# Attention sums of even and odd heads: masked additions and a shuffle on VectorE, or one copy and four transfers between tiles

## The edit

V is interleaved with ones, and so the rows of a block alternate between numerators and sums. For even heads the numerators are on even rows, for odd heads on odd rows. ScalarE copies the whole bank once to a new tile `sums`. SyncE then issues four transfers from `sums`: the numerators go to `num` on the same rows, the sums to `den` on the neighbouring rows. VectorE has the reciprocal and the product left; it does them one step later than before (n % 3 == 1 in place of 0). The rows of `w_o` are loaded in the order that fits, in eight transfers in place of four. TensorE waits for the copy, not for the additions, before it writes the bank again.

```diff
+    sums = place("sums", [P, 2, S], F32, 4)
...
+            def place_sums(g):
+                sp.wait_ge(a_sums, g + 1)
+                if g >= 1:
+                    sp.wait_ge(a_norm, g)
+                for u in range(2):
+                    sp.dma_start(den[u:P:2, :], sums[1 - u:P:2, u, :]).then_inc(n_in, 16)
+                    sp.dma_start(num[u:P:2, :], sums[u:P:2, u, :]).then_inc(n_in, 16)
...
             constant_rows(2)
+            place_sums(0)
             for h in range(2):
                 q_to_dram(2, h)
                 q_to_rows(2, h)
+            place_sums(1)
+            place_sums(2)
             sp.wait_ge(a_st, 2 * NU)
             constant_rows(3)
             for h in range(2):
                 q_to_dram(3, h)
                 q_to_rows(3, h)
+            for g in range(3, NO * B - 1):
+                place_sums(g)
             sp.wait_ge(a_st, 2 * NU * B)
             sp.dma_start(d_part, spill_d).then_inc(d_refilled, 16)
+            place_sums(NO * B - 1)
...
-            def even_heads(g):
+            def copy_sums(g):
                 act.wait_ge(a_pv, g + 1)
                 if g >= 1:
-                    act.wait_ge(a_norm, g)
-                for dst, m in ((num, 4), (den, 5)):
-                    nc.scalar.activation(dst[:, :], sums_bank(g)[:, 0:S], ACT.Copy, scale=pmask[:, m:m + 1])\
-                        .then_inc(a_even, 1)
+                    act.wait_ge(n_in, 64 * g)
+                nc.scalar.copy(sums[:, :, :], sums_bank(g)[:, :].rearrange("p (u q) -> p u q", u=2))\
+                    .then_inc(a_sums, 1)
...
-                    nc.vector.tensor_copy(vp[:, b % 3, :, u, u * HD:(u + 1) * HD],
+                    nc.vector.tensor_copy(vp[:, b % 3, :, u, u:2 * HD:2],
...
-            def odd_heads(g):
-                dve.wait_ge(a_even, 2 * g + 2)
-                for dst, m in ((num, 5), (den, 4)):
-                    nc.vector.scalar_tensor_tensor(out=dst[:, :], in0=sums_bank(g)[:, S:2 * S],
-                                                   scalar=pmask[:, m:m + 1], in1=dst[:, :],
-                                                   op0=ALU.mult, op1=ALU.add).then_inc(a_odd, 1)
             def normalise(g):
-                dve.wait_ge(a_odd, 2 * g + 2)
-                st.did(nc.vector.stream_shuffle(den[:, :], den[:, :], [(r + HD) % (2 * HD) for r in range(2 * HD)]))
-                st.wait()
+                dve.wait_ge(n_in, 64 * (g + 1))
...
-                    if n % 3 == 2 and g >= 1:
-                        odd_heads(g - 1)
-                    if n % 3 == 0 and g >= 2:
+                    if n % 3 == 1 and g >= 2:
                         normalise(g - 2)
...
             normalise(NO * B - 2)
-            odd_heads(NO * B - 1)
...
                 if g >= 2:
-                    pe.wait_ge(a_odd, 2 * g - 2)
+                    pe.wait_ge(a_sums, g - 1)
```

More of the change, by code:

```diff
@@ L271, in macaron_block @@
         a_pv = sem("all_keys_times_v")
-        a_even = sem("even_heads_taken")
-        a_odd = sem("odd_heads_added")
+        a_sums = sem("sums_copied")
+        n_in = sem("sums_placed")
         a_norm = sem("attn_normed")
@@ L402, in _ @@
             for m in range(4):
-                sp.dma_start(wo[32 * m:32 * m + 32, :, :], wo_rows[m]).then_inc(aw_in, 16)
+                for s in range(2):
+                    sp.dma_start(wo[32 * m + s:32 * m + 32:2, :, :], wo_rows[m, s * HD:(s + 1) * HD])\
+                        .then_inc(aw_in, 16)
             for n in (1, 2):
@@ L814, in _ @@
                     if n % 3 == 2 and g >= 0:
-                        even_heads(g)
+                        copy_sums(g)
                     between(b, n)
@@ L818, in _ @@
             silu(2, 0)
-            even_heads(NO * B - 1)
+            copy_sums(NO * B - 1)
             h_high(2, 0)
@@ L1049, in partition_masks @@
                                                ALU.logical_shift_right))
-                st.did(nc.vector.tensor_scalar(pid[:, 3:4], pid[:, 0:1], 31, 4, ALU.bitwise_and,
-                                               ALU.logical_shift_right))
                 st.wait()
@@ L1054, in partition_masks @@
                 st.did(nc.vector.tensor_copy(pmask[:, 7:8], pair))
-                st.did(nc.vector.tensor_copy(pmask[:, 5:6], pid[:, 3:4]))
                 st.wait()
-                for col, src, value in ((0, 6, 0.0), (1, 6, 3.0), (2, 7, 8.0), (3, 7, 9.0), (4, 5, 0.0)):
+                for col, src, value in ((0, 6, 0.0), (1, 6, 3.0), (2, 7, 8.0), (3, 7, 9.0)):
                     st.did(nc.vector.tensor_scalar(pmask[:, col:col + 1], pmask[:, src:src + 1], value, None,
@@ L1578, in _ @@
                 if j == 3:
-                    pe.wait_ge(aw_in, 16 * 12)
+                    pe.wait_ge(aw_in, 16 * 16)
                     pe.wait_ge(w_zeros, 2)
```

## The computation

```python
x = x + 0.5 * ffn(layernorm(x))
# attention of h = layernorm(x)
qkv = h @ Wqkv                       # 32 query heads of 16, one key and one value of 16
scores = jnp.einsum('bqhd,bkd->bhqk', q, k) * scale
scores = jnp.where(causal[None, None], scores + alibi[None], NEG_INF)
probs = jax.nn.softmax(scores, axis=-1)
attn = jnp.einsum('bhqk,bkd->bqhd', probs, v).reshape(B, S, H)
x = x + attn @ Wo
x = x + 0.5 * ffn(layernorm(x))
```

## Where the time went without the edit

| what | value |
|---|---|
| time, median of 3 (lowest, highest) | 606.83 us (606.17, 609.52) |
| the profiled execution: its own time | 611.16 us |
| the profiled execution: its span | 609.4 us |
| TensorE matmul busy | 551.7 us (91%) |
| VectorE busy | 336.6 us (55%) |
| ScalarE busy | 159.8 us (26%) |
| GpSimd busy | 88.6 us (15%) |
| granted TensorE clock, mean | 0.983 |
| chain of waits, by engine | TensorE 51%, VectorE 16%, ScalarE 1% |

### Its profile

The page is one execution under the profiler, slowest core; times in us unless marked ns, Lnnn a source line. Parts: engine busy times, 40 slices in busy tenths (PEclk is TensorE's granted clock), DMA queues, the critical chain, the costliest instruction groups (busy, mean ns, idle before and its releaser), DMA issues.

```text
span 609.4 us, 7322 instructions
## 1 busy us (share of the span) xinstructions
PE 551.7 (91%) x2808; PEld 414.9 (68%) x2808; DVE 336.6 (55%) x681; ACT 159.8 (26%) x286; POOL 88.6 (15%) x115
## 2 busy tenths in 40 slices
PE   1399899999989999959798989879999999999997
PEld 1278677778878777637575445347688887888885
DVE  6796999868141245486668699796111345111112
ACT  1242322321111011233444454554011112111110
POOL 5677000000230000011122232321000000000000
PEclk9999899999999999979899999999999999999999
DMA  7589211069435574202765000002970001000001
GB/s 225 153 259 302 72 53 43 13 144 433 181 69 136 107 88 52 39 1 59 117 118 93 5 1 2 5 1 70 312 223 1 0 2 50 20 1 1 0 1 69
DMA packets 40554, 53.61 MB, mean 88 GB/s; under 512 B 10732, under 2 KB 28246, under 8 KB 39864
## 3 DMA queue, kind: packets, MB, share of 16 engines
q1 hardware_dynamic: 35680, 42.23, 27.2%
q0 software_dynamic: 2656, 10.57, 5.4%
q10 hardware_dynamic: 2184, 0.35, 0.3%
HBM read 36.86 MB, written 16.07 MB: 87 GB/s over the span
## 4 chain that ended last, share of the span: by engine, by line
PE 51%; DVE 16%; issue 1%; ACT 1%; ACTq 1%; DMA 0%
PE bank L1361 25%; PE bank L1381 12%; DVE nm L1119 5%; PE bank L1413 4%; DVE den L1178 3%; PE bank L1443 2%; PE bank L1438 1%; PE bank L1486 1%; PE bank L1506 1%; PE bank L1472 1%; PE bank L1331 1%; DVE xn L880 1%; PE bank L1394 1%; DVE x L962 1%; PE bank L1398 1%
## 5 line engine op out<-in xcount | busy, mean ns | idle before, releaser
L1381 PE MATMUL bank<-w_d,hs 128*128 128x512 f32 (+1 forms) x528 | 128.6, 393 | 2.2 <-DVE hs L953 1.3
L947 DVE TENSOR_TENSOR hf<-sil,bank 128x512 f32<-128x512 f32 (+1 forms) x44 | 30.1, 685 | 163.1 <-PE bank L1361 162.9
L1381 PEld LDWEIGHTS bank<-w_d,hs 128*128 128x128 f32 (+1 forms) x528 | 98.3, 188 | 25.5 <-issue 3.7
L1361 PE MATMUL bank<-xt,w_mid 128*128 128x512 f32 x384 | 91.9, 395 | 3.0 <-DVE hf L947 3.0
L1361 PE MATMUL bank<-xt,w_far 128*128 128x512 f32 (+1 forms) x384 | 92.3, 394 | 0.0
L1361 PEld LDWEIGHTS bank<-xt,w_mid 128*128 128x128 f32 x384 | 73.0, 191 | 18.6 <-DVE hf L947 3.4
L1361 PEld LDWEIGHTS bank<-xt,w_far 128*128 128x128 f32 (+1 forms) x384 | 69.5, 182 | 18.0
L1361 PE MATMUL bank<-xt,w_near 128*128 128x512 f32 x288 | 69.6, 398 | 9.5 <-DVE w_near L916 9.3
L1119 DVE TENSOR_REDUCE nm<-bank 128x2 f32<-128x512 f32 (+1 forms) x96 | 61.7, 683 | 28.4 <-PE bank L1443 28.0
L1361 PEld LDWEIGHTS bank<-xt,w_near 128*128 128x128 f32 x288 | 54.9, 192 | 21.9 <-issue 10.6
L666 ACT ACTIVATE sil<-bank 128x512 f32<-128x512 f32 (+1 forms) x44 | 26.2, 597 | 134.2 <-PE bank L1361 134.2
(11 more groups left out here) (149 smaller groups left out, 623.3 us busy)
## 6 DMA issues: line engine op xcount, KB each, us to landing
gate_up_part<-w_mid SPq DMA_DIRECT2D x1, 4096.0 KB, 15.3
q_rows<-qst SPq DMA_DIRECT2D x16, 256.0 KB, 4.9
w_mid<-gate_up_part SPq DMA_DIRECT2D x4, 1024.0 KB, 8.6
gate_up_part<-w_far SPq DMA_DIRECT2D x1, 3840.0 KB, 24.0
qp_a<-q_rows SPq DMA_DIRECT2D x24, 128.0 KB, 4.4
w_far<-gate_up_part SPq DMA_DIRECT2D x3, 1024.0 KB, 10.0
raw_d<-in_L_ffn_qweight_down SPq DMA_DIRECT2D x10, 256.0 KB, 3.2
x<-in_L_attn_hidden_states SPq DMA_DIRECT2D x8, 256.0 KB, 4.1
```

Source lines behind the costliest of these rows:

```text
L947: nc.vector.tensor_tensor(hf[0:jw(jt(s, p)), n % 2, :], sil[0:jw(jt(s, p)), n % 2, :], up_ps[0:jw(jt(s, p)), :], ALU.mult).then_inc(h_ok, 1)
L1361: ins = nc.tensor.matmul(ps[0:jw(j), :], w_gu(a, k, gu, j), xt[:, b, k, :], start=(k == 0 and q == 0), stop=(k == KT - 1 and q == 2))
L1381: ins = nc.tensor.matmul(acc[t][:, :], hs[0:jw(j), n % 2, a, t * P:(t + 1) * P], w_d[0:jw(j), j, b, :], start=(p == 0 and q == 0), stop=(p ...
```

## Forecast, written ahead of the run

VectorE was taken to set the attention stage's pace, with TensorE not far behind. Gains of 4 and 3 us less 1 us lost gave 6 us, 606.8 to 601.0 us, range 596.5 to 606.5.

## Measured

Run time stayed within half a per cent, up by 0.46%.

The changed kernel takes 610.38 us (median of 25 runs, 608.65 to 614.84); the kernel before, on the same chips, 607.62 us (25 runs). The ratio is 1.0046, with a 95% interval from 1.0027 to 1.0065: slower by about 2.8 us. The profiled execution took 612.37 us, its span is 610.6 us.

A forecast was written before the change was run, and what follows sets the result against it.

The forecast's parts named there:

- about 1 us lost once: On SyncE, the second batch's first placings sit behind query rows needing 4.5 us each way: about 1 us lost once.
- 4.5 us as the time of each way: Query rows on SyncE ahead of the second batch's first placings: 4.5 us to DRAM and 4.5 us back.
- the later place of the product on VectorE: VectorE's products come one step later, which mostly hides the some 4.3 us from copy to placed sums.
- 11.4 us taken from the chain: Attention stage, VectorE: nine pairs of additions and ten shuffles leave the chain of waits, together 11.4 us.
- 4 with scores behind them: Seven groups with scores behind them: about half of the saving comes back, 4 us.
- 3 in the last batch: Last batch of attention: most of the saving there comes back, 3 us.
- TensorE would take over as the limit: Where scores and values overlap, TensorE leaves only 2.4 us of 20 idle, so only about half the saving returns.
- The price of one placing: Placing transfers: 2.2 us issue to landing, 0.51 us an issue; four in a row some 4.3 us, copy to placed sums.
- The rival that the prediction named: One-buffer sums loop stops VectorE every group, 16 times about 0.5 us beyond the saving: about 611 us; slower, chance 0.11.

## Review

### Why the prediction was wrong

Forecast were 601.0 us, a gain of 6; measured were 610.38 us against 607.62, a loss of 2.8. The stretches below run from one transposition of a batch's score maxima on TensorE to the next; the one that matters, from the maxima of batch 1 to those of batch 2, took 41.99 us before the change and 50.86 after it.

**The main cause** is the order of SyncE's list at one place. The four transfers that place the sums of group 3 stood behind two round trips of the query rows of batch 3. The sums were copied by 315.0 us and placed at 332.65; VectorE stood 8.48 us, TensorE 8.19 us, and that stretch took 50.86 us in place of 41.99. With these four transfers alone moved between the two round trips the kernel took 603.79 us beside 608.21 before; with the next group's moved too, 601.69 beside 607.83. From the other side, the kernel before the change, given one stop of VectorE of 5.09 us at the same place, took 613.62 us beside 608.21.

**The step that failed** is the term "about 1 us lost once" for the first placings of the second batch behind the query rows. It was named and mis-sized: against the order with both placings moved, the stretch lost 9.6 us (50.86 less 41.26). The prediction took 4.5 us as the time of each way; its row gives the way back only. It took the later place of the product on VectorE to hide most of the delay. That held for group 1, behind the query rows of batch 2: VectorE stood 3.56 us for it, yet the next reciprocal came only 0.7 us later than with the placing left out (12.96 us after the maxima of batch 1 in place of 12.25). It did not hold for group 3. The prediction did not lay the list out in time: the write of one half 6.14 us, six issues 2.7, the write of the other half 5.75, six issues 2.7, four issues 1.8 to the start of the last and a landing of 4.06, one behind the other. The issuing engine waits for each write's landing, with everything behind it. On this point the Trainium skill ("DMA: Bandwidth & Descriptors", "Anatomy of one DMA — SWDGE (gpsimd) path") states that a transfer's wait on a semaphore is done by the issuing sequencer before it dispatches; by that rule a wait for one transfer holds back all that stand behind it, and the trace agrees for SyncE (no placing between 307.3 and 326.8 us, with the sums ready at 315.0).

**The saving was sized somewhat low.** Predicted were 11.4 us taken from the chain and 7 coming back, 4 with scores behind them and 3 in the last batch. With the placing of groups 1 to 15 left out the whole gain was 9.4 us, with an interval of 6.7 to 11.6, so that 7 lies just inside it: by the traces 2.3 and 3.4 us in the two stretches with scores behind them, and 3.3 in the last at an equal clock of 1.00 (42.53, in the kernel before with one wait added for group 3, to 39.23). With the placing the stretch between the maxima of batches 2 and 3 kept its 3.4 us (34.63 to 31.24), in each kernel with the new code. That TensorE would take over as the limit came true: 19.15 of 20 us busy where it had 17.62.

**The forecast was met with the order mended, in part by luck.** The kernel with two placings moved took 601.69 us, a gain of 6.1 where 6 were forecast. But by the medians its saving is 2.4 us more than the 7 that were counted, and its placing costs 3 to 4 us in place of 1: by the traces some 2.4 us in the last batch and 1.55 in the second.

**The price of one placing was about right.** Predicted were 4.3 us from copy to placed sums. Measured are 1.8 us from the first issue to the start of the fourth and 1.9 us from there to landing in the median, about 3.7 together; the prediction counted the fourth issue as well. With row transfers just ahead, the landing alone took 3.9 to 4.9 us.

**The rival that the prediction named**, a loop with one buffer that stops VectorE in all 16 groups, was to give about 611 us. The measured 610.38 us lie beside it by chance; the loop did not decide it. VectorE waited in 7 of 16 groups, 23.0 us in all, and 8.48 of them at one. Between the maxima of batches 2 and 3 the placing costs nothing (31.24 us with it, 31.26 without). The loop is real in the last batch, where there are no scores to compute and the steps are short: with the order mended that stretch still took 41.63 us, 39.23 with the placing left out, so it costs about 2.4 us there and leaves 0.9 of the 3 that were forecast (42.53 before the change at the same clock). Whether a second buffer would give them back was not tried.

**The stretch lost more than VectorE stood.** From the reciprocal of group 3 to the maxima of batch 2 the changed kernel took 15.64 us; both with the placing left out and with two placings moved it took 13.64. So 2.0 us were lost after the stop was over. In the kernel before with one stop it was 1.1 us. In both, TensorE's granted clock was at 0.50 just behind the stop. That the clock makes up this excess is likely, but it was not measured apart from the refilling of the score banks.

### What to carry to other kernels

When work moves from a compute engine to transfers, its price is not only bytes and latency but its place in the list of the engine that issues it. Write that list down in time, with each wait for a landing, and mark when each result is wanted: a small transfer wanted soon must not stand behind a round trip wanted late. The engine that lost work can show as less busy and the kernel still be slower, if it does its own list in order and has one long stop; compare landmarks per batch, since a sum over the stage hides a loss of 9 us beside a gain of 5.

### What the runs showed of the hardware that was not expected

**The clock can make 1.6 us out of the same code.** The kernel before, and the same kernel with one wait added for group 3, run the same instructions in the last batch. In both profiled executions TensorE stood still for 3.10 us, up to 30.9 us after the transposition of the maxima of batch 3. In the first the granted clock was then 0.79 for 2.0 us and 0.52 for the next 2.7; in the second it stayed at 1.00. TensorE in the first and in the second:

```profile
408.36 1.25 PE L1331 MATMUL bank<-ident,xn 128*128 128x128 f32 x8 [3.10 <-DVE xt L886]
...
410.37 1.94 PE L1486 MATMUL bank<-pt_a,vp 128*32 128x256 f32 x16
```

```profile
412.24 1.25 PE L1333 MATMUL bank<-ident,xn 128*128 128x128 f32 x8 [3.10 <-DVE xt L886]
...
413.89 1.07 PE L1488 MATMUL bank<-pt_a,vp 128*32 128x256 f32 x16
```

From the end of the standstill to the first product of gate and up in the second feed-forward step they took 13.22 and 11.62 us. A difference of this size between two traces must be held against the granted clock before it is put down to a change.

The clock, at 1.00 in the window before, was at 0.50 after the standstill of 8.2 us in the changed kernel. A causal-mask and a score matmul that take 0.12 and 0.23 us on the chain of the kernel before took 0.24 and 0.43 us there:

```profile
336.36 0.24 PE bank L1438
336.60 0.43 PE bank L1443
```

Each half of a batch's query rows goes from SBUF to DRAM in two writes of 256 KB. From the issue of the second to landing it took 6.14 and 5.75 us here, and between 4.05 and 7.54 us in the experiments with a placing moved; the median of one write in the kernel before was 4.9 us over all of them. The same four small transfers between tiles took 1.9 us to land in the median, and 4.06 us with six row transfers of 128 KB just ahead of them on the list.
